# A delta-rule layer with experts on one core: front and recurrence put in one block, cross products parted by heads, a new order on all engines

## The chip, the cores and the metric

The kernel is one program on one core of one Trainium2 chip. The metric is the device time of one execution in microseconds (us); of several runs the median counts. The profile is one further execution, recorded instruction by instruction.

## The reference, cut to what matters

Batches B = 4, tokens T = 1024, width D = 256, H = 16 heads of 64, all in float32. The layer is an adaptive layer norm, a gated delta-rule attention and a mixture of experts; only the part up to the attention's output is touched here.

```python
sa, ca, ga, sb, cb, gb = split(silu(c) @ wmod)          # per batch
h = layernorm(x) * (1 + ca) + sa
q, k, v = (silu(causal_conv4(h @ W)) for W in (Wq, Wk, Wv))   # 256 -> 1024 = 16 heads x 64
k = k / max(norm(k), 1e-12)
alpha, beta = sigmoid(h @ Wa + ba), sigmoid(h @ Wb + bb)  # per token and head
for t in range(T):                                      # S is 64 x 64 per batch and head
    S = clip(alpha * S + beta * (v - alpha * (S @ k)) k^T, -5, 5)
    y[t] = S @ q
x = x + ga * ((y * silu(h @ Wg + bg)) @ Wo)
x = x + gb * experts(layernorm(x) * (1 + cb) + sb)       # top 2 of 8, gelu
```

## The kernel before, in words

Four stages follow each other: `front` (layer norm, modulation, the transposed input hT, the gates alpha and beta and the cumulated decays), `delta_fast` (the recurrence), `attn_out` and `moe`. `front` and `delta_fast` are blocks of their own: no engine begins the second before all have ended the first.

The recurrence is worked in 16 turns. A turn is a pair of heads for a pair of batches, so that turns 0 and 1 share weights and take batches 0, 1 and 2, 3. The 1024 tokens of a turn are 16 chunks of 64. Within a chunk the rank-one updates are gathered in a triangular system, which is solved on POOL (GpSimd) for all chunks of the turn at once, in 62 multiply and subtract steps (lines L812, L817) after a scaling (L801, L803); between chunks a state S is carried by TensorE products. The matrix is solved in two 32-row halves, which the cross products join: `rows_of_x` (DVE L1033) and `turn_x` (L1027) transpose the solution, `cross_first` (PE L1330), `keep_cross_first` (ACT L687), `cross_second` (PE L1340) and `keep_cross` (ACT L695) make the corner block, `keep_x` (ACT L680) copies the halves.

Every engine has one list, executed in order, written out by hand as a loop `for it in range(-1, TURNS + 2)` over chunks `c in range(16)`. In one pass four turns are at work: of turn `un = it + 1` the keys are made (`proj_k` PE L1169, convolution taps DVE L882, `silu_k` ACT L616, products `kk` PE L1245, `solve_matrix` DVE L967, `join` ACT L666, `turn_matrix` DVE L975, `norms` and `scalars` DVE L981 to L988); turn `u = it` is prepared (q and v, `solve` on POOL, the cross products, `w_product` PE L1356, `scale_v` DVE L1021, `largest_k` DVE L994, `decayed_q` DVE L1005); turn `tc = it - 1` runs its chain over chunks (`seed_u` PE L1370, `state_into_u` L1379, `state_sum` L1390, ACT `keep_u` L650 and `carry_state` L659, DVE `state` L907 and L910, outputs `y_of_state` L1408 and `y_of_u` L1418); for turn `tb = it - 2` a bound for the clip is made (POOL `bound_terms` L829, PE `z_turned` L1320, DVE scans L942). The first copy of a state, L907, stands once in each turn. POOL's list per pass is bound_terms, three `decay_k` (L854), `clear_x` (L837), the solve, `decay_k`, `gamma_k` (L844), bound_terms. An engine that reaches a step whose input isn't there waits, with all that stands behind it in its list.

In `front`, PE makes the modulation vectors (L344, L349), transposes the normalised rows (L325), multiplies the gates (`gate_product`, L336), turns the logits (L363) and sums the logs (L368 to L372); ACT keeps hT (`keep`, L214) and the logits (L222) and makes roots, sigmoids, exponentials; DVE normalises (L262 to L273). The decays go through memory: `ab_gamma_rows` is stored (SP L197) and read back per turn as `d_qg`, which `decayed_q` needs.

## Time and profile before

| | |
|---|---|
| runs | 1992.31 us median of 3 (1981.5 to 1996.38) |
| profiled execution | 1995.18 us |
| its span, first to last instruction | 1993.6 us |
| mean granted TensorE clock | 0.902 |
| instructions | 59490 |
| PE, DVE, POOL, ACT busy | 84%, 70%, 55%, 44% |

The busy shares are means over all stages. In the rows below, a line such as L1033 is one of the listing above; a wait stands in square brackets with what ended it; times in the timeline are microseconds from the start of the span.

### The profile page before, as it was taken

The numbers are of one execution on the slowest core, as the hardware profiler recorded it, in microseconds if no ns is written. First come the engines' busy times: TensorE is split into PE (matmuls) and PEld (weight loads), VectorE is DVE, ScalarE is ACT, GpSimd is POOL, SyncE is SP. The second block draws the span as 40 slices with busy tenths as digits, with TensorE's granted clock in tenths as the row PEclk, the third lists the DMA queues.
The fourth block names the chain that finished last, engine by engine and source line by source line (L and its number), as shares of the span: only waits on it lengthen the run. The fifth ranks groups of instructions, "written<-read, shape, count | busy, mean of one in ns | idle before, by whom it ended". The sixth has DMA issues, their size and how long they took to land. (4 is left out here: it accounts for less than half of the span.)

```text
span 1993.6 us, 59490 instructions
## 1 busy us (share of the span) xinstructions
PE 1675.7 (84%) x24752; PEld 1159.7 (58%) x24752; DVE 1389.3 (70%) x1884; ACT 878.3 (44%) x1762; POOL 1098.4 (55%) x1363
## 2 busy tenths in 40 slices
PE   7468899899889889889898988945998849999994
PEld 4235556566565565565665556635887746666652
DVE  5367688888889788888888786447788474443341
ACT  4336456555555555655655555313335132222221
POOL 0085586677668568668667767117345005555553
PEclk9678899999999889999989897777999869999997
DMA  3301222222222222222222212236332154444443
GB/s 123 88 24 34 53 66 55 64 66 66 64 76 57 60 68 62 68 56 65 64 55 67 54 45 55 60 109 242 128 127 95 53 213 95 87 81 87 84 84 40
DMA packets 89031, 156.53 MB, mean 79 GB/s; under 512 B 15676, under 2 KB 54084, under 8 KB 87564
## 3 DMA queue, kind: packets, MB, share of 16 engines
q1 hardware_dynamic: 72860, 124.76, 21.4%
q0 software_dynamic: 15904, 27.93, 7.5%
q8 instruction: 202, 3.31, 0.7%
q14 instruction: 65, 0.53, 0.1%
HBM read 112.53 MB, written 40.12 MB: 77 GB/s over the span
## 5 line engine op out<-in xcount | busy, mean ns | idle before, releaser
L1169 PE MATMUL d_ps<-hT,turn_shared 128*128 128x512 f32 x768 | 411.4, 643 | 28.3 <-DMA d_cw<-convp_in 10.4
L817 POOL TENSOR_TENSOR turn_shared<-turn_shared,d_tmp 128x31 f32<-128x31 f32 (+15 forms) x496 | 290.9, 586 | 38.9
L812 POOL TENSOR_TENSOR d_tmp<-turn_shared 128x31 f32<-128x31 f32 (+15 forms) x496 | 284.9, 574 | 38.9
L882 DVE SCALAR_TENSOR_TENSOR turn_shared<-d_ps,d_cw,turn_shared 128x1023 f32<-128x1023 f32 (+2 forms) x192 | 243.9, 1271 | 6.1 <-ACT turn_shared L601 3.8
L1169 PEld LDWEIGHTS d_ps<-hT,turn_shared 128*128 128x128 f32 x768 | 128.3, 195 | 112.2 <-issue 75.7
L2236 POOL DMA_INDIRECT out<-m_yo,m_slot_i x71 | 113.4, 1597 | 134.2 <-DVE m_yo L2336 99.6
L2215 ACT ACTIVATE m_hm<-m_ps,m_b_tile 128x128 f32<-128x128 f32 x284 | 81.2, 368 | 229.6 <-PE m_ps L2384 226.7
L659 ACT ACTIVATE d_S<-d_S,gamma_chunk 128x64 f32<-128x64 f32 x448 | 130.0, 339 | 81.7 <-DVE d_S L910 74.5
L650 ACT ACTIVATE d_U<-d_ps 128x128 f32<-128x128 f32 x256 | 70.0, 273 | 196.6 <-PE d_ps L1379 193.3
L829 POOL TENSOR_TENSOR d_Z<-d_um,d_kmax 128x1024 f32<-128x1024 f32 x32 | 62.6, 1956 | 160.7 <-PE d_ps L1320 160.7
L2374 PE MATMUL m_ps<-m_w,m_xs 128*128 x284 | 138.8, 612 | 10.9 <-issue 10.3
L2228 POOL DMA_INDIRECT m_xt<-rows_scratch,m_slot_i x71 | 70.4, 991 | 126.9 <-DVE m_slot_i L2313 96.0
L601 ACT ACTIVATE turn_shared<-d_ps,d_cw 128x1024 f32<-128x1024 f32 x64 | 77.2, 1207 | 141.9 <-PE d_ps L1169 119.4
L122 PE MATMUL o_po<-wo_split,y_high 128*128 128x256 f32 x512 | 102.9, 304 | 43.6 <-DVE y_low L115 43.6
L882 DVE SCALAR_TENSOR_TENSOR d_v_made<-d_ps,d_cw,d_v_made 128x1023 f32<-128x1023 f32 (+2 forms) x96 | 122.6, 1277 | 18.4 <-ACT d_v_made L601 17.0
L2395 PE MATMUL m_ps<-m_w,m_hm 128*128 x568 | 134.3, 380 | 0.0
L910 DVE TENSOR_TENSOR d_S<-d_S,d_ps 128x128 f32<-128x128 f32 x224 | 62.6, 280 | 102.0 <-PE d_ps L1390 89.2
L1979 POOL TENSOR_TENSOR y<-y,g_sb 128x512 f32<-128x512 f32 x48 | 78.8, 1676 | 94.9 <-ACT g_sb L1963 94.9
L1408 PE MATMUL d_ps<-d_S,d_qg 64*64 64x64 f32 x1920 | 124.7, 241 | 5.3 <-issue 4.2
L122 PEld LDWEIGHTS o_po<-wo_split,y_high 128*128 128x128 f32 x512 | 87.9, 211 | 46.1 <-issue 31.3
L1245 PE MATMUL d_ps<-turn_shared 64*64 64x64 f32 x4096 | 88.2, 246 | 30.2 <-ACT d_WT L709 16.4
L1408 PEld LDWEIGHTS d_ps<-d_S,d_qg 64*64 64x64 f32 x1920 | 89.9, 145 | 36.3 <-issue 28.5
(239 smaller groups left out, 3702.0 us busy)
## 6 DMA issues: line engine op xcount, KB each, us to landing
turn_shared<-steps_scratch SPq DMA_DIRECT2D x64, 256.0 KB, 3.9
d_qg<-gamma_scratch SPq DMA_DIRECT2D x64, 256.0 KB, 4.7
y_scratch<-d_yT SPq DMA_DIRECT2D x256, 64.0 KB, 1.8
d_arow<-ab_scratch SPq DMA_DIRECT2D x128, 128.0 KB, 3.0
y<-y_scratch SPq DMA_DIRECT2D x8, 2048.0 KB, 8.3
m_w<-w_in SPq DMA_DIRECT2D x16, 512.0 KB, 10.5
turn_shared<-x_in SPq DMA_DIRECT2D x4, 1024.0 KB, 11.2
turn_shared<-x_by_half_in SPq DMA_DIRECT2D x8, 512.0 KB, 6.9
```

The source lines that it names most:

```text
L122: ins = nc.tensor.matmul(dst, lhs(a).bitcast(F32R), rhs(b).bitcast(F32R), start=first and n == 0, stop=last and n == 2)
L659: last = nc.scalar.activation(S[:, (c + 1) % SLOTS, b2, :], S[:, c % SLOTS, b2, :], ACT.Identity, scale=gC[:, b2, tc * NCW + c:tc * NCW + ...
L812: nc.gpsimd.tensor_tensor(tv, Tq[:, s + 1:, s].rearrange("p (r a) -> p r a", a=1).broadcast_to([P, left, known]), X[:, s, 0:known].rearran ...
L817: nc.gpsimd.tensor_tensor(X[:, s + 1:, 0:known], X[:, s + 1:, 0:known], tv, ALU.subtract).then_inc(s_sub, 1)
L882: nc.vector.scalar_tensor_tensor(out=dst[:, j + 1:], in0=src[:, 0:T - 1 - j], scalar=cw[:, u // BP % 2, n, 2 - j:3 - j], in1=dst[:, j + 1: ...
L1169: return nc.tensor.matmul(dst[:, g, :], w[:, m % 2, n, dc, :], hT[:, dc, at:at + G], start=(dc == 0), stop=(dc == DC - 1))
L1245: last = nc.tensor.matmul(heads_in(at)[rows64(b2), h, c % HC, :], kT[rows64(h), c, b2, :], by(c, h, b2), start=True, stop=True)
L1408: last = nc.tensor.matmul(y_ps(c, h, b2), qg[rows64(h), tc % 2, b2, here(c)], S[rows64(h), c % SLOTS, b2, :].rearrange("p (j v) -> p j v", ...
L2215: last = nc.scalar.activation(hm[:, j % 2, f * P:(f + 1) * P], ps[:, 2, f * P:(f + 1) * P], ACT.Gelu, bias=b1_t[:, f, j:j + 1])
L2236: nc.gpsimd.indirect_dma_start(out, bass.IndirectOffsetOnAxis(ap=slot_i[:, j:j + 1], axis=0), yo[:, j % YRING, :], None, compute_op=ALU.ad ...
L2374: last = nc.tensor.matmul(ps[:, j % 2, :], xs[:, j % 2, dc * P:(dc + 1) * P], w1_s[:, bass.ds(e, 1), dc, :].rearrange("p a f -> p (a f)"), ...
L2395: last = nc.tensor.matmul(dst, hm[:, j % 2, f * P:(f + 1) * P], w2_s[:, bass.ds(e, 1), f, :].rearrange("p a d -> p (a d)"), start=f == 0, ...
```

## The change

`front` is no longer a block. It returns a tuple `Front` of small functions, which `delta_fast` calls in its own block. The passes it = -1 and it = 0 become a list without a loop on each engine, in which the front's steps stand between those of turn 0 and the key steps of turn 1; the loop starts at it = 1.

For that the front's arrays move: the rows of batches 0 and 1 lie in `gate1`, those of 2 and 3 in the end of the shared area, and scratch arrays lie where `qg`, `A`, `Vp`, `WT` are used later, with waits (`rows_free`, `logs_free`, `all_free`) before those are first written. Batches 1 and 3 are normalised on POOL. The modulation is made in two parts, the one for this layer norm first. Sigmoids are taken per pair of batches; the step gates have an array of their own that POOL clears.

`cross_first`, `cross_second`, `keep_cross_first` and `keep_cross` are each parted in two by head k, with two counts per turn in their semaphores.

The order in the loop changes on all engines. On PE, kk(un) goes from c = 14 to c = 15, behind w_product(u, 0) and seed_u(u, 0); cross_first goes from c = 12 to c = 13, and the halves 4 to 6 of y_of_state and y_of_u(4), y_of_u(5), formerly behind it, stand before it. silu_k, keep_w(tc, 0), join, solve_matrix, scale_v(tc, 1), turn_matrix, norms and scalars stand at the head of the next pass; largest_k goes before solve_matrix. POOL's list per pass is gamma_k, four decay_k, bound_terms, clear_x, the solve, bound_terms. On SP, store_y(tc, 0) goes before alpha_rows and step_rows.

```diff
+    def steps(act, bp):
+        act.wait_ge(s_a, GH * 2 * (bp + 1))
+        rows = logit[0:H].rearrange("h (b t) -> h b t", b=B)
+        nc.scalar.activation(pair_of(a0, bp), pair_of(rows, bp), ACT.Sigmoid).then_inc(s_l, 1)
...
+    def normalise_pool(pool, b):
+        pool.wait_ge(s_rs, b + 1)
+        for i in tiles(b):
+            nc.gpsimd.tensor_scalar(xs[b][:, i - b * NT, :], xs[b][:, i - b * NT, :], mv[:, i, 0:1], rstd[:, i:i + 1],
+                                    ALU.subtract, ALU.mult).then_inc(s_n[b % 2], 1)
...
+    def rows_free(eng):
+        eng.wait_ge(s_a0, 32)
+        eng.wait_ge(s_col, 3)
+
+    def logs_free(eng):
+        eng.wait_ge(s_p, B * GH + 3)
+        eng.wait_ge(s_l, 7)
+
+    def all_free(eng):
+        eng.wait_ge(s_o, 160)
+        eng.wait_ge(s_p, B * GH + 3)
+        eng.wait_ge(s_m, 6)
...
+            f.load(sp, 0)
             weights(0)
+            f.load(sp, 1)
             sp.dma_start(msk[:], mask_d).then_inc(s_c, 16)
-            step_rows(0, 0)
+            f.load(sp, 2)
             weights(1)
             sp.dma_start(bg_sb[:], bg).then_inc(s_gw, 16)
-            for it in range(-1, TURNS + 2):
+            f.store_steps(sp, 0)
+            step_rows(0, 0)
+            step_rows(0, 1)
+            f.store_steps(sp, 1)
+            step_rows(1, 0)
+            f.store_gates(sp)
+            f.store_gammas(sp)
+            f.stored(sp)
+            gamma_rows(0)
+            f.store_alphas(sp)
+            step_rows(1, 1)
+            step_rows(2, 0)
+            for it in range(1, TURNS + 2):
...
+            f.silu(act)
+            f.root(act, 0)
+            f.keep(act, 0)
+            f.root(act, 1)
+            f.keep(act, 1)
+            f.logits(act, 0)
+            f.logits(act, 1)
+            f.root(act, 2)
+            f.keep(act, 2)
+            f.keep(act, 3)
+            f.logits(act, 2)
+            f.logits(act, 3)
+            f.keep(act, 4)
+            f.steps(act, 0)
+            first_k(0, 0)
+            f.logits(act, 4)
+            f.root(act, 3)
+            f.keep(act, 5)
+            f.keep(act, 6)
+            first_k(0, 1)
+            f.logits(act, 5)
+            silu_k(0, 0)
+            f.logits(act, 6)
+            f.keep(act, 7)
+            silu_k(0, 1)
+            f.logits(act, 7)
+            f.steps(act, 1)
+            join(0)
+            first_q(0, 0)
+            f.betas(act, 0)
+            first_q(0, 1)
+            f.betas(act, 1)
+            silu_q(0, 0)
+            root(0)
+            first_v(0, 0)
+            f.sizes(act)
+            silu_q(0, 1)
+            silu_v(0, 0)
+            keep_k(0, 0)
+            first_v(0, 1)
+            f.gammas(act)
+            silu_v(0, 1)
+            keep_k(0, 1)
+            f.alphas(act)
+            first_k(1, 0)
+            first_k(1, 1)
+            keep_cross_first(0, 0)
+            keep_cross_first(0, 1)
+            keep_x(0)
+            keep_cross(0, 0)
+            keep_cross(0, 1)
+            for it in range(1, TURNS + 2):
                 un, u, tc, tb = it + 1, it, it - 1, it - 2
                 new_k, prep, chain, bound = un < TURNS, 0 <= u < TURNS, 0 <= tc < TURNS, tb >= 0
                 for c in range(NCW):
                     if prep and c == 0:
-                        first_q(u, 0)
+                        silu_k(u, 0)
+                        silu_k(u, 1)
+                    if chain and c == 0:
+                        keep_w(tc, 0)
+                    if prep and c == 0:
+                        join(u)
...
+            f.clear_steps(pool)
+            f.normalise_pool(pool, 1)
+            f.normalise_pool(pool, 3)
+            clear_x(0)
+            solve(0)
+            for it in range(1, TURNS + 2):
                 un, u, tc, tb = it + 1, it, it - 1, it - 2
                 new_k, prep, chain, bound = un < TURNS, 0 <= u < TURNS, 0 <= tc < TURNS, tb >= 0
-                if bound:
-                    bound_terms(tb, 0)
                 if chain:
+                    gamma_k(tc)
                     decay_k(tc, 0)
                     decay_k(tc, 1)
                     decay_k(tc, 2)
+                    decay_k(tc, 3)
+                if bound:
+                    bound_terms(tb, 0)
                 if prep:
                     clear_x(u)
                     solve(u)
-                if chain:
-                    decay_k(tc, 3)
-                if prep:
-                    gamma_k(u)
                 if bound:
                     bound_terms(tb, 1)
...
+            f.moments(dve, 0)
+            f.invert(dve, 0)
+            f.normalise(dve, 0)
+            f.modulation(dve, 0)
+            f.moments(dve, 1)
+            f.invert(dve, 1)
+            f.modulation(dve, 1)
+            f.moments(dve, 2)
+            f.moments(dve, 3)
+            f.invert(dve, 2)
+            f.normalise(dve, 2)
+            f.invert(dve, 3)
+            tap_k(0, 0, 0)
+            tap_k(0, 0, 1)
+            tap_k(0, 0, 2)
+            decay(0, 0)
+            tap_k(0, 1, 0)
+            tap_k(0, 1, 1)
+            tap_k(0, 1, 2)
+            decay(0, 1)
+            solve_matrix(0, 0)
+            solve_matrix(0, 1)
+            turn_matrix(0)
+            tap_q(0, 0, 0)
+            norms(0)
+            tap_q(0, 0, 1)
+            f.turn_betas(dve, 0)
+            tap_q(0, 0, 2)
+            scalars(0)
+            tap_q(0, 1, 0)
+            f.gates(dve)
+            tap_q(0, 1, 1)
+            tap_q(0, 1, 2)
+            f.turn_betas(dve, 1)
+            tap_v(0, 0, 0)
+            tap_v(0, 0, 1)
+            f.mins(dve)
+            f.logs(dve)
+            tap_v(0, 0, 2)
+            turn_norm(0)
+            attention(0, 0)
+            tap_v(0, 1, 0)
+            attention(0, 1)
+            tap_v(0, 1, 1)
+            f.turn_gammas(dve)
+            tap_v(0, 1, 2)
+            decayed_q(0)
+            largest_k(0)
+            scale_v(0, 0)
+            decay(1, 0)
+            rows_of_x(0)
+            turn_x(0)
+            tap_k(1, 1, 0)
+            tap_k(1, 0, 0)
+            tap_k(1, 0, 1)
+            tap_k(1, 1, 1)
+            tap_k(1, 0, 2)
+            tap_k(1, 1, 2)
+            decay(1, 1)
+            for it in range(1, TURNS + 2):
                 un, u, tc, tb = it + 1, it, it - 1, it - 2
                 new_k, prep, chain, bound = un < TURNS, 0 <= u < TURNS, 0 <= tc < TURNS, tb >= 0
                 for c in range(NCW):
                     if prep and c == 0:
-                        tap_q(u, 0, 0)
+                        solve_matrix(u, 0)
+                        solve_matrix(u, 1)
+                    if bound and c == 0:
+                        update_max(tb, 2)
+                    if chain and c == 0:
+                        scale_v(tc, 1)
+                    if prep and c == 0:
+                        turn_matrix(u)
+                        norms(u)
+                        scalars(u)
...
+                    if prep and c == 12:
...
                         rows_of_x(u)
                         turn_x(u)
...
+                    if new_k and c == 14:
                         tap_k(un, 1, 2)
                         decay(un, 1)
-                    if bound and c == 13:
+                    if prep and c == 14:
...
+            def cross_first(u, k):
+                if k == 0:
+                    if u == 0:
+                        f.gammas_made(pe)
+                    pe.wait_ge(s_xn, u + 1)
+                    if u:
+                        pe.wait_ge(s_x2, 2 * u)
                 for n in range(NCW):
-                    for k in range(2):
-                        for b2 in range(2):
-                            last = nc.tensor.matmul(cross_at(b2, k * NCW + n, 1), TTx[quad(b2, 0), k * NCW + n, :],
-                                                    Xn[quad(b2, 0), k * NCW + n, :], start=True, stop=True)
+                    for b2 in range(2):
+                        last = nc.tensor.matmul(cross_at(b2, k * NCW + n, 1), TTx[quad(b2, 0), k * NCW + n, :],
+                                                Xn[quad(b2, 0), k * NCW + n, :], start=True, stop=True)
                 last.then_inc(s_p1, 1)
...
+            f.mod_products(pe, 0)
+            f.turned(pe, 0)
+            f.mod_products(pe, 1)
+            f.gate_product(pe, 0)
+            f.turned(pe, 1)
+            f.gate_product(pe, 1)
+            f.turned(pe, 2)
+            proj_k(0, 0, 0)
+            f.turned(pe, 3)
+            f.gate_product(pe, 2)
+            f.gate_product(pe, 3)
+            f.turned(pe, 4)
+            proj_k(0, 0, 1)
+            f.gate_product(pe, 4)
+            proj_k(0, 0, 2)
+            proj_k(0, 0, 3)
+            f.turned(pe, 5)
+            proj_k(0, 1, 0)
+            proj_k(0, 1, 1)
+            f.gate_product(pe, 5)
+            proj_k(0, 1, 2)
+            f.turned(pe, 6)
+            proj_k(0, 1, 3)
+            f.gate_product(pe, 6)
+            f.turned(pe, 7)
+            f.gate_vectors(pe)
+            f.gate_product(pe, 7)
+            kk(0, 0)
+            kk(0, 1)
+            proj_q(0, 0, 0)
+            proj_q(0, 0, 1)
+            proj_q(0, 0, 2)
+            proj_q(0, 0, 3)
+            proj_q(0, 1, 0)
+            proj_q(0, 1, 1)
+            f.turn_logits(pe, 0)
+            proj_q(0, 1, 2)
+            proj_q(0, 1, 3)
+            f.turn_logits(pe, 1)
+            proj_v(0, 0, 0)
+            proj_v(0, 0, 1)
+            proj_v(0, 0, 2)
+            proj_v(0, 0, 3)
+            proj_v(0, 1, 0)
+            proj_v(0, 1, 1)
+            k_turned(0, 0)
+            proj_v(0, 1, 2)
+            proj_v(0, 1, 3)
+            kq(0, 0)
+            f.sums(pe)
+            kq(0, 1)
+            k_turned(0, 1)
+            proj_k(1, 0, 0)
+            proj_k(1, 0, 1)
+            proj_k(1, 0, 2)
+            proj_k(1, 0, 3)
+            v_turned(0, 0)
+            proj_k(1, 1, 0)
+            proj_k(1, 1, 1)
+            proj_k(1, 1, 2)
+            proj_k(1, 1, 3)
+            cross_first(0, 0)
+            cross_first(0, 1)
+            cross_second(0, 0)
+            cross_second(0, 1)
+            w_product(0, 0)
+            seed_u(0, 0)
+            kk(1, 0)
+            kk(1, 1)
+            proj_q(1, 0, 0)
+            for it in range(1, TURNS + 2):
...
+                    if prep and c == 13:
+                        cross_first(u, 0)
+                    if prep and c == 15:
                         w_product(u, 0)
-                    if chain and c == 14:
-                        y_of_state(tc, 6, 0)
+                        seed_u(u, 0)
+                    if chain and c == 15:
+                        y_of_u(tc, 6)
                     if new_k and c == 15:
+                        kk(un, 0)
+                        kk(un, 1)
...
+                    if prep and c == 14:
+                        cross_second(u, 0)
                     if chain and c == 14:
                         seed_u(tc, 15)
+                    if prep and c == 14:
+                        cross_second(u, 1)
+                    if bound and c == 14:
+                        z_turned(tb, 1)
```

## Rows read from the trace of the kernel before

**Rows 1.** Windows by stage: length, busy time of each engine, clock, DMA share, GB/s.

```profile
0.00:75.00 75.00, 45.84 (x292) 26.80 (x292) 31.36 (x116) 33.58 (x44) 0.40 (x5) 0.85 0.32 102
...
608.20:681.70 73.50, 64.51 (x1350) 42.65 (x1349) 61.98 (x72) 38.53 (x74) 50.82 (x73) 0.93 0.25 65
```

**Rows 2.** The first copy of the state, one line's instructions: min/median/max ns, first and last start.

```profile
L907 DVE COPY d_S<-d_ps x16: 277/279/291, 174.5 to 1254.3; 128x128 f32<-128x128 f32 x16
```

**Rows 3.** Timeline of POOL around the end of a solve: start, duration, wait.

```profile
650.12 0.24 POOL L817 TENSOR_TENSOR turn_shared<-turn_shared,d_tmp 128x31 f32<-128x31 f32 x1
...
680.69 1.91 POOL L801 TENSOR_TENSOR turn_shared<-turn_shared,d_tmp 128x1024 f32<-128x1024 f32 x1 [0.73 <-DVE d_tmp L988]
```

**Rows 4.** Timelines of DVE, ACT and PE in the same stretch.

```profile
650.39 2.06 DVE L1033 STREAM_TRANSPOSE turn_shared<-turn_shared 128x1024 f32<-128x1024 f32 x1 [1.51 <-POOL turn_shared L817]
...
652.51 1.29 PE L1330 MATMUL d_ps<-turn_shared 32*32 32x32 f32 x128 [1.22 <-DVE turn_shared L1033]
...
656.91 2.18 ACT L680 ACTIVATE d_XTz<-turn_shared 128x1024 f32<-128x1024 f32 x2
...
661.05 2.39 ACT L695 ACTIVATE d_XTz<-d_ps 32x512 f32<-32x512 f32 x4 [1.97 <-PE d_ps L1340]
...
667.30 0.30 PE L1245 MATMUL d_ps<-turn_shared 64*64 64x64 f32 x3 [0.47 <-ACT d_WT L709]
...
669.43 2.48 DVE L967 TENSOR_TENSOR turn_shared<-d_ps,turn_shared 128x512 f32<-128x512 f32 x4 [0.99 <-PE d_ps L1245]
...
671.95 2.12 ACT L666 ACTIVATE turn_shared<-turn_shared 32x1024 f32<-32x1024 f32 x2 [4.79 <-DVE turn_shared L967]
...
675.85 1.22 DVE L1021 TENSOR_TENSOR d_Vp<-d_ps,d_n 128x1024 f32<-128x1024 f32 x1 [1.75 <-PE d_ps L1273]
```

**Rows 5.** Timeline of PE: products of the chain and outputs in a run.

```profile
654.75 0.68 PE L1418 MATMUL d_ps<-d_U,d_A 64*64 64x64 f32 x16
655.27 0.40 PE L1370 MATMUL d_ps<-d_Vp,gate_second 64*64 64x64 f32 x8
655.50 0.45 PE L1408 MATMUL d_ps<-d_S,d_qg 64*64 64x64 f32 x8
655.75 0.33 PE L1379 MATMUL d_ps<-d_S,d_WT 64*64 64x64 f32 x8
...
660.60 0.42 PE L1340 MATMUL d_ps<-turn_shared 32*32 32x32 f32 x10 [1.93 <-issue]
```

**Rows 6.** Groups by line within the first 75 us: busy time, mean ns, idle before.

```profile
L336 PE MATMUL f_ps<-hT,wab_sb 128*32 128x512 f32 x32 | 15.0, 597 | 0.7 <-ACT hT L214 0.7
...
L344 PE MATMUL f_ps<-silu_c,wmod_sb 128*128 128x4 f32 x48 | 10.4, 354 | 10.9 <-ACT silu_c L225 10.9
...
L325 PE MATMUL f_ps<-ident,turn_shared 128*128 128x128 f32 x64 | 8.7, 282 | 0.0
...
L237 ACT ACT_TABLE_LOAD x1 | 1.3, 1283 | 0.0
```

**Rows 7.** Timeline of the front's end and turn 0.

```profile
66.60 3.83 SPq L197 DMA_DIRECT2D gamma_scratch<-ab_gamma_rows  x8
...
75.49 9.21 PE L1169 MATMUL d_ps<-hT,turn_shared 128*128 128x512 f32 x16 [10.40 <-DMA d_cw<-convp_in]
...
93.00 3.69 PE L1245 MATMUL d_ps<-turn_shared 64*64 64x64 f32 x128 [8.30 <-ACT turn_shared L616]
...
103.94 1.90 POOL L801 TENSOR_TENSOR turn_shared<-turn_shared,d_tmp 128x1024 f32<-128x1024 f32 x1 [0.73 <-DVE d_tmp L988]
```

**Rows 8.** Timelines at the end of turn 0's solve and the start of turn 1's.

```profile
146.95 2.04 DVE L1033 STREAM_TRANSPOSE turn_shared<-turn_shared 128x1024 f32<-128x1024 f32 x1 [4.12 <-POOL turn_shared L817]
...
173.48 1.90 POOL L801 TENSOR_TENSOR turn_shared<-turn_shared,d_tmp 128x1024 f32<-128x1024 f32 x1 [0.73 <-DVE d_tmp L988]
```

**Rows 9.** Timeline of DVE after the last solve.

```profile
1228.22 2.07 DVE L1033 STREAM_TRANSPOSE turn_shared<-turn_shared 128x1024 f32<-128x1024 f32 x1 [0.45 <-POOL turn_shared L817]
...
1254.26 0.29 DVE L907 COPY d_S<-d_ps 128x128 f32<-128x128 f32 x1 [2.32 <-PE d_ps L1390]
```

More of the change, by code:

```diff
@@ L652, in carry_state @@
             def carry_state(tc, c):
+                if tc == 0 and c == 1:
+                    f.gammas_made(act)
                 act.wait_ge(s_st, (NCW - 1) * tc + c)
@@ L705, in keep_w @@
             def keep_w(u, hf):
+                if u == 0 and hf == 0:
+                    f.all_free(act)
                 act.wait_ge(s_wp, 2 * u + hf + 1)
@@ L1467, in _ @@
-                    if prep and c == 4:
-                        proj_v(u, 1, 2)
+                        proj_q(u, 1, 1)
+                        proj_q(u, 1, 2)
+                    if bound and c == 2:
+                        y_of_u(tb, 7)
+                    if chain and c == 3:
+                        y_of_u(tc, 0)
+                    if chain and c == 4:
+                        y_of_u(tc, 1)
                     if prep and c == 5:
-                        kq(u, 0)
+                        proj_v(u, 1, 3)
@@ L1596, in _ @@
+                    if bound and c == 14:
+                        z_turned(tb, 1)
             pe.wait_ge(s_mx, 2 * TURNS + 3)
```

846 lines of the change are left out of this document (423 added, 423 removed).

## The prediction

> **What bounds the kernel now.** I read first the windows by stage, since the busy shares over the whole span mix stages with different limits. In a turn of the recurrence PE is busy 64.5 of 73.5 us and DVE 62.0, POOL 50.8 and ACT 38.5 [rows 1]: no engine is full, two are near it, so the order of waits decides. In the first 75 us PE works 45.8, DVE 31.4 and POOL 0.4 [rows 1].
>
> Then the marks of the turns. The first state copy stands 16 times from 174.5 to 1254.3 [rows 2], a period of 1079.8 / 15 = 72.0 us. The change can act on three things: the time ahead of the first mark, 15 periods, and what follows the last mark. The stages behind the recurrence, attention output and experts, are not in the diff; I take them as they are.
>
> Then POOL's timeline, for what closes a period. Turn 0's scaling starts at 103.94 and its solution is taken up at 146.95 [rows 7, 8]: scaling and solve cost 43.0 us, with POOL working all the time. The rest of a period, 72.0 - 43.0 = 29.0 us on the mean, I call the boundary: from the end of a solve to the next scaling. In the turn shown it goes from 650.36 to 680.69, 30.3 us [rows 3]. It is a chain over DVE, PE and ACT [rows 4]: the transpose at 650.39, cross_first at 652.51, keep_x at 656.91, keep_cross until 663.44, kk from 667.30, solve_matrix until 671.91, join until 674.07, scale_v at 675.85 after a wait of 1.75 us for PE, then the matrix is turned and scaled at 680.69. That loop sets the period; but cross_first also waited 1.22 us for the transpose, so PE arrives there only 1.2 us before the loop does. Two limits lie close together, and this is what the forecast turns on.
>
> **The prologue.** The block's end goes: now the first projection starts at 75.49 although hT was long made, after 10.40 us of waiting for weights [rows 7], and POOL begins its first scaling at 103.94. In the new list PE has work from the moment the modulation weights are there, 10.9 us [rows 6]. Ahead of kk(0) it must do two thirds of the modulation products (32 of the 48 records, 10.4 x 2/3 = 6.9), all transposes (8.7), the gate products (15.0) [rows 6], the gate vectors, eight products that I put at no more than a whole kk (3.7, rows of the same stretch), and 16 projection records (9.2) [rows 7]: 10.9 + 6.9 + 8.7 + 15.0 + 3.7 + 9.2 = 54.4. With about 5 us of gaps, half of the waits that the 75 us show beyond PE's 45.8 and the 10.9 at the start and the last projection wait (75 - 45.8 - 10.9 - 10.4 = 7.9), kk(0) starts near 59. From kk to the first scaling it took 103.94 - 93.00 = 10.9 us [rows 7]. In the new list three taps of q stand between the turned matrix and the scalars; by POOL's list nothing stands in the way. At 1.3 us a tap (an estimate from the 128 x 1024 DVE step of 1.22 [rows 4]) that is 3.9. The scaling comes at 59.5 + 10.9 + 3.9, near 74: 30 us earlier. ACT reads the same rows in order, and is the lesser bound.
>
> What is moved along costs: normalising of batches 1 and 3 on POOL (idle there, 0.4 of 75 us [rows 1]; 16 steps, each between the cost of the DVE step it replaces and some 1.3 us, hidden if batch 1 is ready before PE wants its transposes, and up to 8 us late if not); the stores and loads of the steps, which SP now waits for one at a time; and the queue of SP behind store_gammas, which waits with everything after it.
>
> A second path could end later: the decays go to memory and back before decayed_q, and in DVE's list largest_k, scale_v, decay and the transpose of the solution stand behind it. Now the stores are issued from 66.60, 3.83 us [rows 7]. In the new list the exponentials on ACT come behind betas, sizes and the silus of q, and I place the turned decays at 99, their stores at 104, the reload at 111 and the four DVE steps behind it (some 8 us) at 119. The solve of turn 0 ends at 74 + 43 = 117. So the transpose comes at 119 rather than at 146.95: a gain of 28. From there to the second scaling it took 173.48 - 146.95 = 26.5 [rows 8]; the halves and the missing chain of a turn before make it some 24, so 143 instead of 173.48. **The prologue is worth 30 us**, between 20 (reload 10 us later) and 36.
>
> Weighed against this: the sigmoids, roots, silus and exponentials now alternate. A load of a function table takes 1.28 us [rows 6], and I count 15 loads up to the end of turn 0's work in place of 9: 6 x 1.28 = 7.7 us of ACT, which are in the times above. The Trainium skill, in "ScalarE: Activation LUTs", section "Table sets: the hidden batching unit", wants activations batched by table set; the front before did so, and the new list breaks it. By that rule the gain should be smaller by up to the 7.7, and this is one of the rivals below.
>
> **The turns.** The solve loop first, segment by segment [rows 3, 4].
> - Solve end to cross_first, 2.15: unchanged.
> - cross_first to the end of keep_cross, 10.93: in halves the second product lies under the first copy, and PE's second product lies under keep_x, with the PE stall of 1.93 [rows 5] that stood there. What is left is 0.65 + 2.39 + 2.18 + 2.39 = 7.6. Saved: 3.3. If keep_x no longer hides it, each half costs 0.6 more.
> - Then to kk, 3.86: silu_k stands right behind keep_cross, keep_w after it; saved about 1.5.
> - kk to the scaling, 13.39: scale_v no longer waits 1.75 for PE, as v_turned lies under solve_matrix and join; largest_k moves ahead. Saved about 1.7.
> Together 6.5, from 30.3 to 23.8. Against that, steps of the recurrence's chunks on ACT and DVE are squeezed in as before; some 2 to 3 us that I give back: 25.6 to 26.6. The loop of POOL would allow 43.0 + 26.1 = **69.1 us**.
>
> Now PE. From kk to the next cross_first it has 72.0 - 14.8 (652.51 to 667.30 [rows 4]) = 57.2 us, of which 1.2 are waits: 56.0 of work. The new order puts into this stretch six groups of y_of_state, two of y_of_u and chunk 12's recurrence, and takes out two seeds, one y_of_u and a state product. By start to start [rows 5] a group of 8 costs 0.25 (655.50 to 655.75), 16 of y_of_u 0.52: 6 x 0.25 + 2 x 0.52 + 0.75 - (0.46 + 0.52 + 0.27) = +2.0. By their busy times it would be 6 x 0.45 + 2 x 0.68 + 1.1 - 1.8 = +3.4. I take +2.2, nearer to the spacing. cross_first to kk shrinks from 14.8 to 10.0, but w_product, a seed and y_of_u(6) now stand ahead of kk: 11. The loop of PE is 58.2 + 11 = 69.2, and a stall of 1.9, where it falls into it, is not hidden any more: up to **71.1 us**. Between 69.1 and 71.1 the later loop wins in each turn; as the stall need not stand there in every turn I take 70.6, a gain of 1.4 a period. 1.4 x 14 = **20 us**. The bounds: 3 us a turn (42) if PE hides all, and a loss of 1 us a turn (14).
>
> **The tail.** Solve end to the last state copy takes 1254.26 - 1228.20 = 26.1 [rows 9], the same chain without new keys. With 3.3 from the halves and 1.5 from the order: **5 us**, between 0 and 8.
>
> **The sum.** The profiled execution took 1995.2 us, 0.14% over the median of 1992.3, and 1.6 beyond its span. 1995.2 - 30 - 20 - 5 = 1940. A difference of about 1%, 20 us, is what a measurement of this kernel can tell from no change.
>
> **The rivals.**
> - Turns unchanged: what the cross products save, PE's list takes back, since cross_first is queued behind more. For it: the slack of 1.22 us is all there was. Against it: the loop has a saving of 6.5. It gives 1995 - 30 - 5 = 1960. Chance 0.2.
> - Turns follow the solve loop: PE's stalls sit in the waits. It gives 69.1 x 14 against 72.0 x 14, -41, so 1995 - 30 - 41 - 5 = 1919. For it: PE is busy only 64.5 of 73.5. Chance 0.17.
> - Prologue held up by the exchange of decays or by ACT's table loads: its gain is 15, and 1955 with the turns as forecast. By the skill's rule alone, 1995 - 22 - 25 = 1948. Chance 0.12.
> - Slower. PE comes late to cross_first in each turn: all key projections and the outputs up to half 6 are ahead of it, POOL idles at the end of the solve, and every us is paid 14 times. With the prologue and tail giving 35, the kernel is slower than before from 74.5 us a turn on, and by over 1% from 76. For it: PE busy plus the 3.4 and two stalls gives 56.0 + 3.4 + 3.9 + 14.8 = 78. Against it: then cross_first to kk would have to stay at 14.8 though its parts overlap. At +4 a turn: 1995 - 35 + 56 = 2016. Chance 0.07.
> - The front does not overlap (a wait brings the lists to a stand): 1995 - 25 = 1970. Chance 0.04.
>
> The forecast itself has 0.4. The range 1908 to 1976 leaves out the slower rival and the ends of the faster one. Faster by over 1% are the forecast, the second rival, most of the first and the third: 0.85; within 1% 0.08; slower 0.07.
>
> **What would show it.** Right: POOL's first scaling near 74 and its second near 143; marks of the state copy 70.6 us apart; cross_first without a wait for the transpose, and POOL's idle between solve and scaling down from 29 to 26 to 28; the last mark near 1199 (1254 - 55). Wrong: a period at 69 (PE was not the limit) or over 73 (PE late, with POOL idle and the wait ahead of cross_first gone); the first transpose of a solution later than 120 with DVE waiting for the reloaded decays; a first scaling after 85, with PE or ACT waiting for normalised rows.

## The result and the profile after

The changed kernel takes 1983.04 us (median of 20 runs, 1969.83 to 1991.96) against 1988.89 us of the kernel before (20 runs): ratio 0.9956, 95% interval 0.994 to 0.9972 (the quotient of the two medians alone is 0.9971). It is faster, by 0.3 to 0.6% and not by the 2.8% of the forecast, and lies above the stated range of 1908 to 1976. The profiled execution took 1984.33 us, its span is 1982.8.

The marks of the turns come first: one line's instructions, the first state copy of each turn.

```profile
L1052 DVE COPY d_S<-d_ps x16: 281/282/291, 155.3 to 1243.6; 128x128 f32<-128x128 f32 x16
```

Beside [rows 2]: the first copy comes 19.2 us earlier (155.3 for 174.5), the last only 10.7 (1243.6 for 1254.3). The period is 1088.3 / 15 = 72.55 us, 0.57 longer than before. What follows the last copy is unchanged: 1982.8 - 1243.6 = 739.2, before 1993.6 - 1254.3 = 739.3. So in these two executions the prologue gained 19 and the turns gave 8 of it back.

The windows by stage, the first 75 us and one turn, columns as in [rows 1]:

```profile
0.00:75.00 75.00, 54.35 (x360) 29.29 (x360) 39.58 (x107) 37.39 (x45) 26.02 (x22) 0.98 0.36 124
590.60:662.60 72.00, 65.74 (x1353) 44.61 (x1352) 62.52 (x72) 39.59 (x76) 50.57 (x72) 0.95 0.25 67
```

PE is busier in the 75 us, as meant, and POOL works 26 us there; but in a turn PE's busy time went up, to 65.7 of 72.0 from 64.5 of 73.5 [rows 1], though it does the same products. The groups by line of PE from 229 to 1175 us, some 13 turns, show where. Ahead stand the products of cross_second and cross_first after the change:

```profile
L1566 PE MATMUL d_ps<-turn_shared 32*32 32x32 f32 x1664 | 45.6, 226 | 11.1 <-ACT turn_shared L771 11.1
...
L1556 PE MATMUL d_ps<-turn_shared 32*32 32x32 f32 x1664 | 31.2, 190 | 0.0
```

And the same stretch of the kernel before:

```profile
L1340 PE MATMUL d_ps<-turn_shared 32*32 32x32 f32 x1664 | 22.1, 212 | 9.3 <-issue 9.3
...
L1330 PE MATMUL d_ps<-turn_shared 32*32 32x32 f32 x1664 | 17.3, 193 | 8.0 <-DVE turn_shared L1033 5.1 <-issue 2.9
```

As many records, nearly twice the busy time: 76.8 for 39.4 us in 13 turns, 2.9 us a turn. One boundary shows it on the clock; the timeline of POOL, DVE, ACT and PE:

```profile
633.46 0.24 POOL L957 TENSOR_TENSOR turn_shared<-turn_shared,d_tmp 128x31 f32<-128x31 f32 x1
...
635.00 0.71 DVE L1061 STREAM_TRANSPOSE d_yT<-d_ps 128x512 f32<-128x512 f32 x1
635.63 2.03 DVE L1186 STREAM_TRANSPOSE turn_shared<-turn_shared 128x1024 f32<-128x1024 f32 x1
...
637.92 1.12 PE L1379 MATMUL d_ps<-hT,turn_shared 128*128 128x512 f32 x2
638.97 1.20 PE L1556 MATMUL d_ps<-turn_shared 32*32 32x32 f32 x64
...
640.38 1.20 PE L1556 MATMUL d_ps<-turn_shared 32*32 32x32 f32 x64
...
642.74 1.19 ACT L771 ACTIVATE turn_shared<-d_ps 32x512 f32<-32x512 f32 x2
...
643.98 1.20 PE L1566 MATMUL d_ps<-turn_shared 32*32 32x32 f32 x64 [0.87 <-ACT turn_shared L771]
...
646.23 2.40 ACT L778 ACTIVATE d_XTz<-d_ps 32x512 f32<-32x512 f32 x4
...
652.91 2.27 PE L1463 MATMUL d_ps<-turn_shared 64*64 64x64 f32 x128 [0.30 <-ACT d_WT L794]
...
657.93 1.22 DVE L1174 TENSOR_TENSOR d_Vp<-d_ps,d_n 128x1024 f32<-128x1024 f32 x1 [0.73 <-PE d_ps L1494]
...
662.78 1.90 POOL L941 TENSOR_TENSOR turn_shared<-turn_shared,d_tmp 128x1024 f32<-128x1024 f32 x1 [0.73 <-DVE d_tmp L1137]
```

Half the products take 1.20 us; before, all 128 took 1.29 [rows 4]. And the chain starts late: the solve ends at 633.70, DVE takes the solution up 1.9 us later, behind turn_y, and PE begins cross_first only after its key projections (L1379), 5.3 us after the solve (2.2 before [rows 3, 4]). scale_v's wait is down to 0.73 from 1.75 [rows 4], as forecast. The boundary here is 29.1 us.

One boundary can mislead. The means over the boundaries of turns 2 to 13, taken from the starts and ends in the traces of before, after and the run e1 told below (the kernel after with the cross products of both heads together), are in us:

| segment of the boundary | before | after | e1 | change that the prediction forecast |
|---|---|---|---|---|
| end of solve to cross_first | 2.35 | 4.64 | 4.68 | none |
| cross_first to end of keep_cross | 10.75 | 10.32 | 9.42 | -3.3 |
| end of keep_cross to kk | 4.04 | 4.37 | 3.62 | -1.5 |
| kk to scaling | 11.90 | 10.28 | 10.42 | -1.7 |
| whole boundary | 29.04 | 29.61 | 28.14 | -6.5, of which 2 to 3 given back |

The prologue, in the timeline of PE, SP, POOL, DVE:

```profile
76.46 1.90 POOL L941 TENSOR_TENSOR turn_shared<-turn_shared,d_tmp 128x1024 f32<-128x1024 f32 x1 [3.78 <-DVE d_tmp L1137]
...
88.08 1.40 DVE L334 TENSOR_TENSOR log_alpha<-ab_min,ab_size 128x256 f32<-128x256 f32 x2
...
97.14 1.12 PE L403 MATMUL d_ps<-log_alpha,tri 128*128 128x512 f32 x2
...
103.78 3.83 SPq L215 DMA_DIRECT2D gamma_scratch<-ab_gamma_rows  x8
...
109.03 2.37 SPq L617 DMA_DIRECT2D d_qg<-gamma_scratch  x4
...
116.67 3.68 POOL L986 TENSOR_TENSOR d_k_by_gamma<-gate_second,gamma_tok 128x2048 f32<-128x2048 f32 x1
116.89 5.61 DVE L1154 TENSOR_TENSOR d_qg<-d_qg,turn_shared 128x2048 f32<-128x2048 f32 x1 [11.98 <-DMA d_qg<-gamma_scratch]
...
127.94 2.02 DVE L1186 STREAM_TRANSPOSE turn_shared<-turn_shared 128x1024 f32<-128x1024 f32 x1
...
133.10 7.36 DVE L1027 SCALAR_TENSOR_TENSOR turn_shared<-d_ps,d_cw,turn_shared 128x1023 f32<-128x1023 f32 x6 [1.29 <-ACT turn_shared L684]
...
155.43 1.90 POOL L941 TENSOR_TENSOR turn_shared<-turn_shared,d_tmp 128x1024 f32<-128x1024 f32 x1 [0.73 <-DVE d_tmp L1137]
```

The row at 103.78 is the store of the decays, the one at 109.03 the issue of their reload. The first scaling at 76.5 is near the 74 of the forecast. The transpose of turn 0's solution at 127.9 is 11 us behind the end of the solve (116.7): DVE waited 12 us for the reloaded decays, and decayed_q then took 5.61 us while POOL's gamma_k ran.

### The profile page after: what moved, and what is told of

Its sections match the earlier page's. It is cut to its first block and busy times, and to the rows that moved or that the text cites. A ratio compares the mean times of both kernels' runs of the same rounds, so it can differ in the third digit from the quotient of the medians.

```text
span 1982.8 us, 59488 instructions
## 1 busy us (share of the span) xinstructions
PE 1689.7 (85%) x24736; PEld 1185.0 (60%) x24736; DVE 1388.9 (70%) x1870; ACT 886.7 (45%) x1770; POOL 1118.4 (56%) x1379
## 5 line engine op out<-in xcount | busy, mean ns | idle before, releaser
L1379 PE MATMUL d_ps<-hT,turn_shared 128*128 128x512 f32 x768 | 415.1, 650 | 24.1 <-DVE d_Vp L1174 11.3
L1027 DVE SCALAR_TENSOR_TENSOR turn_shared<-d_ps,d_cw,turn_shared 128x1021 f32<-128x1021 f32 (+2 forms) x192 | 245.0, 1278 | 23.5 <-ACT turn_shared L684 19.6
L1379 PEld LDWEIGHTS d_ps<-hT,turn_shared 128*128 128x128 f32 x768 | 129.1, 197 | 114.3 <-issue 84.9
L2670 PE MATMUL m_ps<-m_w,m_xs 128*128 x284 | 139.3, 613 | 11.6 <-issue 10.1
L122 PEld LDWEIGHTS o_po<-wo_split,y_high 128*128 128x128 f32 x512 | 87.2, 209 | 44.5 <-issue 29.1
L2632 DVE SCALAR_TENSOR_TENSOR m_yo<-m_biased,m_slot_w,m_xt 128x256 f32<-128x256 f32 x71 | 34.4, 485 | 109.1 <-DMA out<-m_yo,m_slot_i 108.2
L2691 PEld LDWEIGHTS m_ps<-m_w,m_hm 128*128 128x128 f32 x568 | 102.4, 190 | 11.3 <-issue 0.4
L684 ACT ACTIVATE turn_shared<-d_ps,d_cw 128x1024 f32<-128x1024 f32 x64 | 77.1, 1204 | 60.3 <-PE d_ps L1379 26.9
## 6 DMA issues: line engine op xcount, KB each, us to landing
m_w<-w_in SPq DMA_DIRECT2D x16, 512.0 KB, 10.3
```

The costliest lines, as they stand in the source:

```text
L122: ins = nc.tensor.matmul(dst, lhs(a).bitcast(F32R), rhs(b).bitcast(F32R), start=first and n == 0, stop=last and n == 2)
L1027: nc.vector.scalar_tensor_tensor(out=dst[:, j + 1:], in0=src[:, 0:T - 1 - j], scalar=cw[:, u // BP % 2, n, 2 - j:3 - j], in1=dst[:, j + 1: ...
L1379: return nc.tensor.matmul(dst[:, g, :], w[:, m % 2, n, dc, :], hT[:, dc, at:at + G], start=(dc == 0), stop=(dc == DC - 1))
L2670: last = nc.tensor.matmul(ps[:, j % 2, :], xs[:, j % 2, dc * P:(dc + 1) * P], w1_s[:, bass.ds(e, 1), dc, :].rearrange("p a f -> p (a f)"), ...
L2691: last = nc.tensor.matmul(dst, hm[:, j % 2, f * P:(f + 1) * P], w2_s[:, bass.ds(e, 1), f, :].rearrange("p a d -> p (a d)"), start=f == 0, ...
```

## The experiments

The theory from these rows: the prologue gained 19 us; the parted products cost twice PE's time and eat what the new order could give. The rivals: the halves only look long and hide elsewhere; or the prologue's gain is lost whatever the order. Ratios are to the kernel before, with their intervals; the kernel before itself had medians from 1988.9 to 1994.1 beside the different runs, so kernels are best compared by ratio.

**e1, cross products of both heads together again**, at the first half's place:

```diff
-                for n in range(NCW):
-                    for b2 in range(2):
-                        last = nc.tensor.matmul(cross_at(b2, k * NCW + n, 1), TTx[quad(b2, 0), k * NCW + n, :],
-                                                Xn[quad(b2, 0), k * NCW + n, :], start=True, stop=True)
-                last.then_inc(s_p1, 1)
+                if k == 0:
+                    for n in range(NCW):
+                        for kk_ in range(2):
+                            for b2 in range(2):
+                                last = nc.tensor.matmul(cross_at(b2, kk_ * NCW + n, 1), TTx[quad(b2, 0), kk_ * NCW + n, :],
+                                                        Xn[quad(b2, 0), kk_ * NCW + n, :], start=True, stop=True)
+                    last.then_inc(s_p1, 2)
...
```

The cut part does the same to cross_second.

> The changed kernel with the cross products of both heads again issued alternately in one run of 128, at the place of the first half; the copies on ACT stay in halves. Theory (products parted by head take twice PE's time, 1.13 us for 64 as for 128 before, and PE's list sets the period): 4 x 1.13 us of PE become 2 x 1.2, about 2.1 us a turn less over 15 turns, so about 1952 us (1945 to 1962), with state copies 70.4 us apart. Rival (the halves lie under other work): 1983 us within 5, period 72.6.

1966.18 us, ratio 0.988 (0.9852 to 0.9908). PE's timeline:

```profile
628.97 1.29 PE L1558 MATMUL d_ps<-turn_shared 32*32 32x32 f32 x128
```

and the marks:

```profile
L1052 DVE COPY d_S<-d_ps x16: 281/283/291, 155.4 to 1221.6; 128x128 f32<-128x128 f32 x16
```

128 products in 1.29 us again; period 1066.2 / 15 = 71.1. The theory holds in kind, and its time is missed: the parting costs about 17 us (1983.0 - 1966.2; 15 by the ratios), half of what was expected. PE's busy time per turn had grown by 2.9 us, the period falls by 1.5; why the rest does not come out is not shown.

**e2, the new prologue with the old order of the loop** (products together; what the old pass 0 did at its end is appended to the prologue's lists):

```diff
+            silu_k(1, 0)
+            silu_k(1, 1)
+            keep_w(0, 0)
+            join(1)
...
+            gamma_k(0)
...
+            solve_matrix(1, 0)
+            solve_matrix(1, 1)
+            scale_v(0, 1)
+            turn_matrix(1)
+            norms(1)
+            scalars(1)
...
```

The three pieces stand at the ends of the prologue's lists of ACT, POOL and DVE; the loops behind them have the bodies of the kernel before, but for steps called once per head.

> The new prologue with the old order of the loop on all engines, cross products issued for both heads together. Theory (the prologue is worth the 19 us by which the first state copy came earlier, and the new order of the turns gave 8 back, the tail 2): first copy near 155, period 72.0, about 1969 us (1964 to 1975). Rival (the gain of the prologue is lost in the first turns whatever the order, since turns 1 to 3 wait for what the prologue left): 1980 us or more, with periods above 73 in the first three turns.

1966.60 us, ratio 0.9883 (0.9862 to 0.9904); marks:

```profile
L1057 DVE COPY d_S<-d_ps x16: 278/279/291, 154.9 to 1233.2; 128x128 f32<-128x128 f32 x16
```

First copy at 154.9, period 71.9: as the theory expected. The prologue alone is worth 23 us, and all of it stays: the first copy comes 19.6 us earlier than before, the last one 21.1 (1233.2 for 1254.3 [rows 2]). With e1 the change falls into three parts, by ratios of 1990 us: prologue -23, parting +15 (0.9956 against 0.988), new order -1 (0.988 against 0.9883): together -9.

**e3, the kernel before with its products issued head by head** (the loop over k moved outside the loop over n, nothing else).

> The kernel before with the cross products issued head by head and nothing else changed: still one count, one place. Theory (twice PE's time, and both products lie on the boundary's chain): cross_first and cross_second 1.2 us longer each, 2.4 x 16 = 38 us at most, less what stalls there hide; 2010 to 2027 us. Rival (the order of issue costs nothing; in the changed kernel the halves only looked long): 1989 us within 5.

2012.91 us, ratio 1.011 (1.0085 to 1.0134). cross_first in its timeline of PE, 128 records for the 1.29 us of [rows 4]:

```profile
660.73 2.12 PE L1330 MATMUL d_ps<-turn_shared 32*32 32x32 f32 x128 [0.49 <-DVE turn_shared L1033]
```

So the order of issue alone costs 23 us there, within the expected 2010 to 2027. The rival of hidden halves is out.

**e4, another order at the end of the prologue:** on DVE scale_v(0,0), largest_k(0), decay(1,0) and the transposes ahead of decayed_q(0), on ACT first_k(1) behind keep_x(0).

> The changed kernel with another order of a few steps of the prologue: on DVE scale_v(0,0), largest_k(0), decay(1,0) and the two transposes of turn 0's solution go ahead of decayed_q(0), which waits for the reloaded decays; on ACT first_k(1) goes behind keep_x(0). Theory (the second path, the decays' way through memory, holds back the solution of turn 0 by 11 us): the transpose starts with the end of the solve, first state copy near 145 instead of 155, about 1973 us (1970 to 1977). Rival (the keys of turn 1 then come late and hold the second scaling where it is): 1983 us within 4.

1982.47 us, ratio 0.9961 (0.9938 to 0.9983): the rival. The timeline of all engines says why:

```profile
113.20 1.22 DVE L1174 TENSOR_TENSOR d_Vp<-d_ps,d_n 128x1024 f32<-128x1024 f32 x1 [9.77 <-PE d_ps L1494]
...
116.53 5.37 DVE L1102 TENSOR_TENSOR_SCAN turn_shared<-turn_shared 128x1024 f32<-128x1024 f32 x1
...
125.47 2.48 DVE L1154 TENSOR_TENSOR d_qg<-d_qg,turn_shared 128x2048 f32<-128x2048 f32 x1
...
130.88 2.30 ACT L684 ACTIVATE turn_shared<-d_ps,d_cw 128x1024 f32<-128x1024 f32 x2
...
133.22 7.36 DVE L1027 SCALAR_TENSOR_TENSOR turn_shared<-d_ps,d_cw,turn_shared 128x1023 f32<-128x1023 f32 x6 [5.26 <-ACT turn_shared L684]
```

The transpose came at 121.8 instead of 127.9, yet the taps of turn 1's keys begin at 133.2 as in the changed kernel (133.1). They wait for first_k(1) (ACT L684). It overwrites q and so needs decayed_q(0), but that ended at 127.95; first_k(1) begins at 130.88, without idle time, because this run's own move put it behind keep_x(0). So e4 does not show what the new order on DVE alone would give.

**e7, keys first**, on top of e1: v_turned(0,0) ahead of proj_k(1) on PE; on DVE scale_v(0,0), decay(1,0), transposes, decayed_q(0), taps batch by batch, largest_k(0) last.

> As e1_joined (1966 us), with another order in the prologue: on PE v_turned(0,0) ahead of proj_k(1); on DVE scale_v(0,0), decay(1,0), the two transposes, decayed_q(0), then the taps of k of turn 1 batch by batch, decay(1,1), and largest_k(0) last. Theory (after the decays' way through memory it is the six taps of turn 1's keys that hold the second scaling, as first_k(1) may write q's place only after decayed_q(0)): silu_k(1) comes 6 us earlier, first state copy near 149.5 instead of 155.4, 1960 us (1956 to 1963). Rival (another wait takes the place): first copy at 155 within 2, 1966 us.

1960.78 us, ratio 0.9849 (0.9816 to 0.9881), the fastest of all, and the theory's time. Here first_k(1) starts with the end of decayed_q(0); the taps begin at 125.03 and the first copy comes at 148.7, 6.7 earlier than in e1. In **e14**, the same prologue before the old order, the whole runs do not repeat the gain:

> As e2_prologue (old order of the loop, 1966.6 us), with the prologue's order of e7_keys_first. Theory (the new order, apart from the parting, is worth nothing, and the prologue's mend 5.5 us in either): 1961 us within 4, as e7. Rival (the new order was worth the 0.8 us a turn by which the periods of e1 and e2 differ in their profiles, 12 us, and e2's median hid it): 1966 to 1972 us.

1970.37 us, ratio 0.9892 (0.984 to 0.9943): the rival's time. By the marks the prologue's gain is there too: the first copy comes at 149.9 and the last at 1227.4, 5.0 and 5.8 us earlier than in e2. Between e7 and e14 the new order is worth 8 us by the medians, between e1 and e2 one; the intervals overlap. In their profiles, one execution each, the periods differ by 0.8 us (71.08 and 71.89 for e1 and e2, 71.09 and 71.83 for e7 and e14), 11 or 12 us over 15 periods, while what follows the last mark, 734.7 to 741.6 us, differs by as much as half of that. So the new order is worth between nothing and 12 us, not 20.

**e5 to e12, moving single steps, to find why.** On the mean over turns 2 to 13 of their timelines cross_first starts 2.4 us after the solve in e2 and 4.5 in e7. e5 puts the transposes ahead of turn_y(tc,2) on DVE; e6 also cross_first ahead of four key projections and an output group.

> As e1_joined (1966 us), and on DVE the two transposes of the solution go ahead of turn_y(tc, 2). Theory A (PE is late at cross_first, DVE's transposes come late only because turn_y(2) ahead of them waits for PE's outputs): the transposes start with the end of the solve, but cross_first still starts 3.5 to 4.7 us after it; 1966 us within 5. Theory B (DVE's list holds the chain): cross_first starts 1.2 us earlier in each turn, 1949 us (1944 to 1955).

> As e5_rows_first, and on PE cross_first goes ahead of the four key projections and the output group that stand before it in chunk 13. Theory A: cross_first starts near 2.3 us after the solve, the moved work (about 2.7 us) fills PE's waits for the copies on ACT; the boundary shrinks by 1 to 2.3 us, 1938 to 1954 us, about 1946. Rival (PE's total work sets the period, whatever the place): 1966 us within 6, the waits only move.

2049.30 us (ratio 1.0292, 1.0253 to 1.0332) and 2070.76 us (1.0399, 1.0358 to 1.0439): both theories miss, by 80 us and more. e8, e6 and e7 together, took 2065.68 us (ratio 1.0369); 1940 was expected if both theories held, 1966 if neither. The waits of PE in e5 from 300 to 1200 us (which line for what: us in total, times, longest):

```profile
PE d_ps L1638 <- DVE d_yT L1061: 38.5, 11, 3.8
```

The output group y_of_state(6), ahead of cross_first, needs the bank that turn_y(2) empties; turn_y(2), now behind the transposes, waits for the solve. PE stands 3.5 us a turn, of the 5.8 by which the period is longer than in e1 (76.87 for 71.08). The granted clock is lower as well, 0.89 for 0.94 between 300 and 1150 us; its share is not shown. So e9 puts y_of_state(6) behind cross_first, e10 then moves the transposes, e11 then cross_first ahead of the projections, e12 then first_k on ACT.

> As e7_keys_first (1960.8 us), and on PE the two groups of y_of_state(6) go from ahead of cross_first to just ahead of cross_second, where PE waits 0.85 us a turn for the copies. DVE's list as in e7. Theory (PE's list ahead of cross_first is part of the 2.3 us by which cross_first comes later than in the kernel before): cross_first 0.5 us earlier and the wait filled, 0.5 to 1 us a turn, 1946 to 1954 us. Rival (DVE's list alone, with turn_y(2) ahead of the transposes): 1961 within 4.

> As e9_outputs_behind, and on DVE the transposes ahead of turn_y(tc, 2). In e5_rows_first this cost 83 us, for PE then waited 3.5 us a turn for turn_y(2) at y_of_state(6), ahead of cross_first. Theory (that wait alone was the price): with y_of_state(6) behind cross_first it is gone, the transposes start with the end of the solve, cross_first 1 to 2 us earlier than in e7: 1936 to 1950 us, about 1943. Rival (DVE blocked at the end of the solve holds up the state copies and taps behind it, whatever PE does): over 1990 us.

> As e10_rows_first_too, and on PE cross_first ahead of the last four projection records of the next keys, the state sum of chunk 13 behind them. Theory (these records, 2.2 us, keep PE from cross_first): 1 to 2 us a turn less than e10, 1920 to 1940 us. Rival (the keys of the next turn then come too late for silu_k, or PE waits at cross_first for the solve with work standing behind it): e10's time or more.

> As e11_cross_first_ahead (1992 us), and on ACT first_k(un, 1) goes from ahead of keep_cross_first to behind it, ahead of keep_x. In e11 cross_first started 3.2 us after the solve, but its copy only at 8.6, behind first_k, which waited for the key projections that now stood behind cross_first on PE. Theory (the lists of ACT and PE are coupled there, and cross_first late is what the new order lost): the copy starts near 4.7, kk near 15.5 instead of 17.7 in e7, the boundary falls from 28.3 to 26.5, 1933 to 1950 us, about 1940. Rival (with cross_first early another list is late, the taps of the keys on DVE or PE's work behind it; the period stays at PE's 71 us): 1960 us within 8.

| | us | ratio (interval) | cross_first after the solve, period | what held |
|---|---|---|---|---|
| e9 | 1962.37 | 0.9865 (0.9823 to 0.9908) | 4.2, 71.7 | the rival |
| e10 | 1966.39 | 0.9877 (0.9839 to 0.9915) | 4.1, 71.4 | neither |
| e11 | 1992.23 | 0.9994 (0.9974 to 1.0015) | 3.2, 74.2 | the rival |
| e12 | 2010.66 | 1.0084 (1.0052 to 1.0115) | 2.9, 75.3 | neither |

The fourth column is from the profiles (e7: 4.5 and 71.1). e10 shows that the wait for turn_y was e5's price: with y_of_state(6) out of the way the same move of the transposes costs 4 us or nothing, and not 83. In none does an earlier cross_first shorten the turn. In e11 it starts 3.2 us after the solve, but ACT's list has first_k, which needs the projections now behind it, ahead of the copy. Timeline of ACT:

```profile
646.84 1.20 ACT L684 ACTIVATE turn_shared<-d_ps,d_cw 128x1024 f32<-128x1024 f32 x1 [3.03 <-issue]
648.07 1.19 ACT L771 ACTIVATE turn_shared<-d_ps 32x512 f32<-32x512 f32 x2
```

In e12 the first of the two copies is early (4.6 us after the solve on the mean, 6.0 in e7), but the second, behind a state step, ends later than in e7 (10.1 for 9.3). And the taps of the keys wait for first_k instead, a wait of DVE from 300 to 1200 us:

```profile
DVE turn_shared L1028 <- ACT turn_shared L684: 53.9, 26, 4.2
```

**e13, the halves of keep_cross_first next to each other**, the state step between them behind.

> As e7_keys_first (1960.8 us), and on ACT the two halves of keep_cross_first follow each other, with carry_state(14) and keep_u(14) behind them. In e7 the two copies take 3.3 us from the first's start to the second's end, in the kernel before 2.4. Theory (the chain lies on ACT there): 0.9 us a turn less over 15 turns, 1943 to 1953 us. Rival (the state chain, which then waits, gives it back: PE is held by keep_u and cross_second starts no earlier): 1961 us within 5, or more.

1975.97 us, ratio 0.9907 (0.9878 to 0.9935): the rival. The second half ends 1.1 us earlier than in e7, cross_second no earlier (9.5 and 9.3 us after the solve). PE's waits from 300 to 1150 us in e13, then in e7:

```profile
PE d_ps L1620 <- ACT d_U L733: 44.6, 48, 1.8
```

```profile
PE d_ps L1620 <- ACT d_U L733: 30.0, 48, 1.5
...
PE d_ps L1570 <- ACT turn_shared L771: 10.3, 12, 0.9
```

PE's wait for the copies (10.3 us) is gone, and its wait for the state step that now comes later grew by 14.6.

## Why the prediction was wrong

By the ratios the forecast had the prologue at -30, the turns at -20 and the tail at -5. The runs have the prologue at -23 (e2), and turns and tail together at a loss of 14 instead of a gain of 25. Two steps of the forecast for the turns failed; they stand first below.

- **Turns, halves of the cross products** ("what is left is 0.65 + 2.39 + 2.18 + 2.39"): the first failed step. I took half of the products for half of the time. Measured: 1.20 for 1.29. The segment was to save 3.3 us a turn and saved 0.4, in e1 1.3. The parting cost 15 to 17 us (e1), and in the old order the order of issue alone 23 (e3).
- **Turns, solve end to cross_first** ("2.15: unchanged"): the second failed step. It is 2.3 us longer on the mean, parted or not, which is more than the order gains from kk to the scaling. 1.2 of it come from DVE, which takes the solution up behind turn_y, the rest from PE's list. In e9 to e12 an earlier cross_first gave nothing back, so its own price is not shown.
- **Turns, the order** (forecast -20): 0 to -12 with the products together. kk to scaling fell as forecast (1.6 us on the mean for 1.7). Between the copies of the halves stands a state step now. The period was forecast at 70.6 and is 72.55, in e1 71.08; no run shows that PE's loop is what sets it. The rival "turns unchanged", 1960 us, which I gave 0.2, names the mechanism: cross_first is queued behind more. With the products together the kernel is at 1961 to 1966; that the number fits is in part luck, as the rival had 35 us for prologue and tail.
- **Prologue, first scaling** (forecast 74, solve of turn 0 done at 117): 76.5 and 116.7. The sum of PE's work held: 43.5 us ahead of kk(0), and 43.5 busy. Its waits were 9.4 us, not 5, so kk(0) began at 63.6 for 59.5; from kk to the scaling it took 12.9, not 14.8. That the solve ends where forecast is luck: it took 40.2 us and not the 43.0 of [rows 7, 8], which held steps of POOL beside DVE that were stretched there (one at 132.03 took 2.47 us, the same step 0.61 after the change).
- **Table loads.** Two of them do lie on the way to the first scaling. POOL's normalising of batch 3 waits for a root on ACT, ahead of which a load runs from 42.66 to 43.94; the gate vectors on PE wait for logits that stand behind another load and a silu:

```profile
44.59 11.72 POOL L344 TENSOR_SCALAR turn_shared<-turn_shared,mv,rstd 128x256 f32<-128x256 f32 x8 [16.32 <-DVE rstd L292]
...
51.64 1.83 PE L375 MATMUL d_ps<-ident,turn_shared 128*128 128x128 f32 x8 [3.04 <-POOL turn_shared L344]
...
57.05 1.28 ACT L699 ACT_TABLE_LOAD   x1
...
59.31 0.66 ACT L248 ACTIVATE ab_logit<-d_ps,bab_sb 32x512 f32<-32x512 f32 x1
...
60.02 1.89 PE L362 MATMUL d_ps<-wmod_sb,silu_c 128*4 128x256 f32 x8 [1.84 <-ACT ab_logit L248]
...
63.56 2.10 PE L1463 MATMUL d_ps<-turn_shared 64*64 64x64 f32 x128
```

An estimate from these rows: the two loads took up to 2 x 1.28 = 2.6 us of the 4.1 by which kk(0) came late. No run here changes the loads alone. The Trainium skill, "ScalarE: Activation LUTs", section "Table sets: the hidden batching unit", wants activations batched by table set; the trace agrees in kind, and up to the first scaling the cost is at most a third of the 7.7 us that the prediction allowed for six loads.

- **Prologue, second path** (forecast transpose at 119, second scaling at 143): 127.9 and 155.4; this is the step that made 30 into about 20 at the first mark. Stores began at 103.8, as placed. The reload was issued at 109.0 and landed at 116.9, not at 111. decayed_q took 5.61 us beside gamma_k; in e2, where gamma_k started only after it, 2.29. And the 24 us to the second scaling became 27.5: the taps of turn 1's keys, 7.36 us, begin only at 133.1. This is the exchange of decays of the third rival, which put the gain at 15. Ahead of the stores lies a wait I did not see: the logs are ready at 89.5, the sums stand in PE's list behind other products until 97.1.
- **Tail** (forecast -5): from the last solve to the last copy 28.6 us against 26.1, the parting once more; 24.0 in e1, so the order alone gave 2.
- **The slower rival** did not come, but its mechanism is there: PE does come late to cross_first, and the turns are 0.57 us longer. e5 shows 5.8 us a turn from one output group in the wrong place ahead of cross_first.
- **Slips in the sums**, which decide nothing: half of 7.9 is 4 and not 5; 23.8 and 2 to 3 make 25.8 to 26.8; and the savings were taken from the boundary of one turn, 30.3, where the mean is 29.0.

What stays open: how much of 0 to 12 us the new order is worth, and whether any order goes below 70 us a turn. In e11 to e13 each wait taken from one list came back in another.

## What to carry to other kernels

Before a run of small products is split so that its second half may overlap, read the time of the half in a trace, or see whether the products that alternate are what makes them fast. On engines with lists in a fixed order, moving one step moves a wait: look up which bank or array each step between the old place and the new one needs, and who empties it. The time saved ahead of a long steady loop stayed saved here, by the marks of e2, e7 and e14; the place to check is the second pass, where round trips through memory still run.

## What the runs showed of the hardware

32 x 32 products that alternate over two heads and two batches run 128 in 1.29 us (before, e1); head by head, 64 take 1.20 (after) and 128 take 2.12 (e3). By the code the heads' outputs lie in different quarters of the partitions, the batches' inputs too, so by heads only two of the four places alternate; that this is the reason no run here shows by itself. The Trainium skill, "TensorE: Matmul & The Clock Gate", section "Part 3: Packing small matmuls — row/col tiling", says that products in different 32 x 32 tiles of the array run at the same time; the trace agrees, with a factor of 1.6 (2.12 for 1.29) to 1.9 (twice 1.20 for 1.29) between four places and two.

A DVE step with two inputs from SBUF beside POOL's gamma_k took 5.61 us for 2.29 alone; in e4 it was the scan of the decays, 5.37 for 2.27. In these pairs the one that starts second waits: in the changed kernel gamma_k starts 0.22 us ahead of decayed_q; in e2 decayed_q starts at 116.24 and POOL's last step of the solve at 116.40, and there it is POOL's step that takes 2.23 us for 0.24. The Trainium skill, "SBUF — State Buffer", section "Who interferes with whom", has the two engines lock each other out there; the traces agree, as 5.61 is about 2.29 and most of gamma_k's 3.68.
